# A fused adaptive-mix and grouped-FFN kernel: turning the gathered rows in TensorE's transpose mode, in four 128 by 128 blocks a tile

### What is the reference?

```python
# x: (32, 64, 1024)   cond_128: (32, 128)
h   = gelu(cond @ W0 + b0);  h = gelu(h @ W1 + b1)
att = softmax(h @ W2 + b2)                              # (32, 8)
agg_w = einsum('bk,koi->boi', att, weight[..., 0])      # one 64x64 mix of channels for each b
agg_b = att @ bias_k
mixed = einsum('boi,bih->boh', agg_w, x) + agg_b[:, :, None]

t = mixed.reshape(2048, 1024)[:, perm].reshape(2048, 16, 64)
t = gelu(einsum('bhd,hdm->bhm', t, up))                 # 16 heads, 64 -> 256
t = einsum('bhm,hmd->bhd', t, down)                     # 256 -> 64
out = x + t.reshape(2048, 1024)[:, unperm].reshape(32, 64, 1024)
```

### Which lines change?

`trans` no longer issues 16 float32 products of 64x64 with an identity on the four quadrants of the array. It issues four `transpose` operations, each of a whole 128x128 block: 128 features by the 128 tokens of two neighbouring batches. The data stay the operand that is given as stationary, and the identity, now 128x128, the one that streams. The block's 128 tokens land in the 128 partitions, so that the two batches of a block lie in the two partition halves, as `mix` wants them; `xp` is laid out as (pair, head, feature) in place of (half, half, pair by feature). `trans` still writes two PSUM banks of 256 columns. The copies move the same 128x512 elements, `mix` reads the same 64 adjacent columns of `xp` for each product, and all waits, signals and the order of stages stay.

```diff
-        xp = sb("xp", [P, 2, 2, HALF])
+        xp = sb("xp", [P, 2, PAIRS, HEADS, DH])
...
-                nc.vector.tensor_copy(xp[:, r % 2, :, :], ps[:, ZB:ZB + 2, 0:HALF]).then_inc(s_xp, 1)
+                nc.vector.tensor_copy(xp[:, r % 2, :, :, :].rearrange("p (b a) j d -> p b (a j d)", b=2), ps[:, ZB:ZB + 2, 0:HALF]).then_inc(s_xp, 1)
...
                 for a in range(PAIRS):
-                    for i in range(2):
-                        for j in range(2):
-                            last = nc.tensor.matmul(ps[half(j), bank + i, a * DH:(a + 1) * DH],
-                                                    g[half(i), c, q, (2 * a + j) * CH:(2 * a + j + 1) * CH],
-                                                    cond[half(i), C_ID + i * DH:C_ID + (i + 1) * DH],
-                                                    start=True, stop=True)
+                    last = nc.tensor.transpose(ps[:, bank + a // 2, (a % 2) * P:(a % 2 + 1) * P],
+                                               g[:, c, q, 2 * a * CH:(2 * a + 2) * CH],
+                                               cond[:, C_ID:C_ID + P])
                 last.then_inc(s_trans, 1)
...
                             last = nc.tensor.matmul(ps[half(j), ZB + h, HALF + a * CH:HALF + (a + 1) * CH],
-                                                    xp[half(h), r % 2, j, a * DH:(a + 1) * DH],
+                                                    xp[half(h), r % 2, a, j, :],
                                                     mix_w[half(h), pair, :],
                                                     start=True, stop=True)
```

More of the change, by code:

```diff
@@ L215, in _ @@
             act.wait_ge(s_trans, 1)
-            nc.scalar.activation(xp[:, 0, :, :], ps[:, ZB:ZB + 2, 0:HALF], ACT.Copy).then_inc(s_xp, 1)
+            nc.scalar.activation(xp[:, 0, :, :, :].rearrange("p (b a) j d -> p b (a j d)", b=2), ps[:, ZB:ZB + 2, 0:HALF], ACT.Copy).then_inc(s_xp, 1)
             act.wait_ge(s_aggw, 1)
@@ L222, in _ @@
             act.wait_ge(s_trans, 2)
-            nc.scalar.activation(xp[:, 1, :, :], ps[:, HB + 2:HB + 4, 0:HALF], ACT.Copy).then_inc(s_xp, 1)
+            nc.scalar.activation(xp[:, 1, :, :, :].rearrange("p (b a) j d -> p b (a j d)", b=2), ps[:, HB + 2:HB + 4, 0:HALF], ACT.Copy).then_inc(s_xp, 1)
             def take_rest():
```

### Where does the old version spend its time?

One profiled execution on the slowest core, in us unless ns is written; L12 is line 12 of the kernel. 1 busy time (PEld: TensorE's weight loads), 2 busy tenths in 40 slices (PEclk: granted clock), 3 DMA queues, 4 the chain that ended last, 5 costly groups with the idle time before them and its releaser, 6 DMA issues.

```text
span 159.3 us, 6881 instructions
## 1 busy us (share of the span) xinstructions
PE 149.9 (94%) x3159; PEld 90.8 (57%) x3159; DVE 83.2 (52%) x138; ACT 70.6 (44%) x79; POOL 46.8 (29%) x53
## 2 busy tenths in 40 slices
PE   7787999999999999999999999999999999999950
PEld 6654645566556666566666566665566665664320
DVE  1243165555566556665555566556655555664330
ACT  3855533444444443333444444433334444444500
POOL 3772004444443441122222222211222222222240
PEclk9999999999999999999999999999999999999999
DMA  4677449977777773211111101111111111011131
GB/s 114 162 238 251 136 126 318 359 263 263 266 228 244 256 232 113 72 66 70 70 70 66 56 33 51 70 70 66 70 70 70 66 70 64 35 43 70 66 132 66
DMA packets 7612, 20.51 MB, mean 129 GB/s; under 512 B 1184, under 2 KB 3616, under 8 KB 7584
## 3 DMA queue, kind: packets, MB, share of 16 engines
q0 software_dynamic: 4352, 16.78, 30.4%
q1 hardware_dynamic: 3088, 3.29, 6.8%
q10 hardware_dynamic: 144, 0.00, 0.1%
HBM read 11.67 MB, written 8.40 MB: 126 GB/s over the span
## 4 chain that ended last, share of the span: by engine, by line
PE 91%; ACT 2%; DVE 1%; issue 1%; POOLq 1%; POOL 1%; DVEq 0%
PE ps L462 36%; PE ps L483 33%; PE ps L438 9%; PE ps L416 8%; PE ps L340 2%; PE ps L492 1%; PE ps L381 1%; ACT L211 1%; POOLq L46 1%; ACT hid L240 1%; POOL out L189 1%; DVE g L318 0%; DVE t L299 0%; PE ps L364 0%; PE ps L394 0%
## 5 line engine op out<-in xcount | busy, mean ns | idle before, releaser
L240 ACT ACTIVATE hid<-ps 128x1024 f32<-128x1024 f32 x64 | 62.2, 1022 | 75.4 <-PE ps L462 75.4
L462 PE MATMUL ps<-t,up_w 64*64 64x512 f32 x512 | 63.4, 590 | 1.0 <-DVE t L299 0.7
L189 POOL DMA_INDIRECT out<-g,idx x32 | 30.9, 965 | 101.0 <-DVE g L312 98.6
L483 PE MATMUL ps<-hid,dn 64*64 64x512 f32 x480 | 58.7, 590 | 0.0
L312 DVE TENSOR_TENSOR g<-ps,g 128x512 f32<-128x512 f32 x60 | 41.2, 687 | 26.5 <-PE ps L483 26.5
L285 DVE COPY xp<-ps 128x512 f32<-128x512 f32 x30 | 20.8, 692 | 29.7 <-PE ps L416 29.7
L416 PEld LDWEIGHTS ps<-cond,g 64*64 64x64 f32 x1024 | 24.5, 134 | 13.9 <-issue 10.5
L438 PEld LDWEIGHTS ps<-mix_w,xp 64*64 64x64 f32 x1024 | 24.4, 134 | 13.7 <-issue 8.0
L462 PEld LDWEIGHTS ps<-t,up_w 64*64 64x64 f32 x512 | 22.1, 134 | 14.8 <-issue 14.8
L483 PEld LDWEIGHTS ps<-hid,dn 64*64 64x64 f32 x480 | 20.8, 134 | 13.8 <-issue 12.8
L299 DVE TENSOR_TENSOR t<-ps,mix_b 128x512 f32<-128x512 f32 x32 | 21.9, 683 | 5.4 <-PE ps L438 5.4
(11 more groups left out here) (42 smaller groups left out, 17.8 us busy)
## 6 DMA issues: line engine op xcount, KB each, us to landing
mix_b<-bias_dram SPq DMA_DIRECT2D x3, 256.0 KB, 3.9
up_w<-up_l SPq DMA_DIRECT2D x1, 512.0 KB
dn<-down_l SPq DMA_DIRECT2D x1, 512.0 KB, 6.6
out<-g,idx POOLq DMA_INDIRECT x32, 2.8
up_w<-up_l SPq DMA_DIRECT2D x2, 128.0 KB, 3.4
dn<-down_l SPq DMA_DIRECT2D x2, 128.0 KB, 5.0
up_w<-up_l SPq DMA_DIRECT2D x1, 256.0 KB, 2.8
dn<-down_l SPq DMA_DIRECT2D x1, 256.0 KB, 3.1
```

The costliest lines, as they stand in the source:

```text
L189: pool.indirect_dma_start(out=out, out_offset=bass.IndirectOffsetOnAxis(ap=idx[:, c, q:q + 1], axis=0), in_=g[:, c, q, :], in_offset=None) ...
L240: nc.scalar.activation(hid[:, r % 2, c, :, :], ps[:, HB + 2 * c:HB + 2 * c + 2, :], ACT.Gelu).then_inc(s_gelu, 1)
L462: last = nc.tensor.matmul(ps[half(j), HB + 2 * n + e, :], up_w[half(e), c, n * P + j * DH:n * P + (j + 1) * DH], t[half(e), r % 2, :], sta ...
L483: last = nc.tensor.matmul(ps[half(e), YB + i, :], dn[half(i), c, e, n, :], hid[half(i), r % 2, n, e, :], start=(n == 0), stop=(n == MC - 1))
```

### How long did it take before?

| what | value |
|---|---|
| time, median of 3 | 161.61 us (161.48 to 164.68) |
| profiled execution | 161.38 us, span 159.3 us |
| PE busy | 149.9 us, 94% of the span |
| PE weight loads | 90.8 us (they overlap the matmuls) |
| VectorE / ScalarE / GpSimd busy | 83.2 / 70.6 / 46.8 us |
| mean granted TensorE clock | 0.998 of full speed |

### What was expected?

The prediction took TensorE to bound the steady loop. From 161.6 us it subtracted 7 us gained in trans and added 2 us for array switches, giving 156.6 us, with a range of 154 to 166.

### What happened to the run time?

Slower: a run takes 4.4% more time than it did.

The kernel after takes 168.70 us (median of 4, 168.48 to 169.27) against 162.35 us before (median of 4, 161.48 to 164.68). One run of the kernel before, the one of 164.68 us, was slow and is left out of the ratio, which is 1.0435, with a 95% interval of 1.0389 to 1.0481. The change makes the kernel slower by about 4%. The profiled execution took 168.48 us, with a span of 166.4 us, which is 7.1 us more than before.

The account below looks back on a forecast made before the run.

Parts of the forecast that it names:

- TensorE bounds the loop: Steady loop: TensorE's four stages take 4.38 us a tile, 140 of 161.6 us; trans's change reaches the end about 32 times.
- VectorE keeps its slack: Final addition before down: about 0.6 us of slack against a gain of 0.2, so VectorE should not become the last.
- A block passes at the pace of a bfloat16 product: In trans: one record a float32 block at 0.056 us, four in 0.22 us, so the tile gains 0.22 us.
- The expected 7 us: Whole loop: the total gain from trans at 0.22 us a tile, 7 us in all.
- The row of bfloat16 products: Profile row at the start, taken as nearest: 128 by 128 products, 18 weight loads in 1.01 us, 0.056 us each.
- Each change between quadrants and whole array costs 0.03 us: Around trans, twice a tile: an estimated 0.03 us a switch, 2 us in all; no row showed the price.
- The prediction's own case for a slower kernel: Trans takes 0.45 us plus two switches of 0.06, kernel 165.5 us; chance of slower by over 2% was 0.26.
- the two reasons given: In trans: a float32 block needs two records, or its 128-column load is not hidden, so it costs twice 0.056 us or more.

### Why was the prediction wrong?

The main cause: each tile now leaves the four 64x64 quadrants of TensorE for the whole array and comes back, and each of the two changes leaves it without columns to stream for about 0.15 us, since the next stage's first weight load does not run under the last products of the stage before. The blocks themselves save nothing against that: four take 0.43 us, the 16 products took 0.44. A tile takes 4.65 us in place of 4.37, and the loop's 29 tiles of 0.28 us are 8 us. With the rows turned by the old products, and only one 8-column pass on the whole array put ahead of them, the kernel took 169.51 us against 161.19, and a tile 4.64 us; with four such short passes on the quadrants it took 163.61 us.

- **TensorE bounds the loop, and what trans gains or loses goes to the end: right.** Before and after, the chain of waits through the loop holds nothing but the four stages of TensorE, and 0.28 us a tile came through in full. The prediction multiplied by 32 tiles; 29 of them have their trans in the loop.
- **VectorE keeps its slack: right.** It was busy 83.2 us before and after, and no stage of the loop waited for it. After the change, the final addition that down waits for ended at 92.67 us, and down began at 93.42.
- **A block passes at the pace of a bfloat16 product, 0.056 us, so that four take 0.22 us and the tile gains 0.22: wrong.** A float32 block is one record, as assumed, but its 128 columns take 0.11 us, and four take 0.43 us, what the 16 quadrant products took (0.44 us). The expected 7 us were never there. With blocks of half as many streamed columns, on two row halves of the array, trans fell from 0.59 to 0.39 us a tile and the kernel to 162.84 us, so it is the streaming of float32 columns that sets the pace. The row of bfloat16 products was the wrong neighbour: the same trace held up's float32 records, whose 512 columns take 0.43 us, which for 128 columns makes 0.11.
- **Each change between quadrants and whole array costs 0.03 us, 2 us in all: wrong, five times too small.** The runs show about 0.15 us for each. The prediction gave 0.03 as an estimate and said that no row showed the price; the trace of the kernel before held one, for another pair of modes, shown below. In the trace after, the first block's weights load 0.09 us after up's columns are in, where before the change trans loaded 0.43 us ahead of its first product. The Trainium skill names such a drain on the page TensorEngine Tiling (Array Packing), under Key Properties: a change of the tiling mode, unlike a mere change of tile, drains TensorE. This case's traces agree, and give it the size of 0.15 us. The Trainium skill also says, under Restrictions on the page TensorEngine Tiling (Array Packing), that column tiling rules out transpose mode on float32 input. By that the transposes had to leave the quadrants; no run here tried transpose mode on the quadrants.
- **The prediction's own case for a slower kernel had the right two terms, one of them too small.** It put a block at twice 0.056 us or more and a change at 0.06 us, for 165.5 us (these terms on 32 tiles make 165.8). The 0.11 us a block came true as a number, but for neither of the two reasons given: a block is one record and not two, and the loads of the later blocks do run under the block before. The change was under half of what was measured; the kernel took 168.7 us.
- **The start-up was left out of the sum.** It gave back 1.1 us: the loop begins at 16.09 us in place of 17.17. In the kernel before, one up record waits 0.37 us for nothing that the profile shows, shortly before the loop; that wait is missing after. What it is was not tried, and the rest of the 1.1 us was not traced either.

The price of a change could have been read before. At the last step of the start-up, TensorE goes from products on 128x64 tiles (L381) to `mix` on the quadrants (L438):

```profile
16.75 0.50 PE L381 MATMUL ps<-att_sel,cond 128*64 128x192 f32 x4
16.91 0.33 PE L381 MATMUL ps<-att_sel,cond 128*64 128x192 f32 x2
17.17 0.56 PEld L438 LDWEIGHTS ps<-mix_w,xp 64*64 64x64 f32 x32 [0.28 <-issue]
17.17 0.27 PE L438 MATMUL ps<-mix_w,xp 64*64 64x64 f32 x1
```

The L381 pairs follow each other by 0.16 us (16.75, 16.91), so the columns of the last pair are in at about 17.07. The load of `mix` starts 0.10 us later, having waited for nothing that the profile shows, and the first record is 0.05 us longer than its usual 0.22. That is the same gap of 0.15 us.

Transpose mode did what it is for. On the whole array the same four blocks as plain float32 products took 184.57 us, and trans 1.09 us a tile in place of 0.59. But before the change the turning ran on four quadrants at once, and that had bought as much already.

### What carries over to other kernels?

Look at which part of the array the neighbours of a changed stage use. In this loop, which runs on tiles of the array, a stage on the whole array paid about 0.15 us on entering and again on leaving, so that it would have needed more than 0.3 us of gain at each visit. Such stages might be gathered, to change less often; no run here tried that. Price a new pass from the row with the same data type and the same streamed columns, and compare it with the time that all parallel tiles together take, not with one product.

### What did the runs show of the hardware?

- Float32 transposes of 128x128 blocks, one record each, follow each other by 0.11 us; a record is 0.27 us long, since records overlap. A plain float32 product of the same block makes two records and costs 0.125 us more a block than the transpose (1.09 less 0.59 us, over four).
- Going from 64x64 quadrants to two 64x128 row halves costs about what going to the whole array costs: down behind it takes 1.88 us on the chain in both, and 1.72 us where the quadrants are never left between the two.
- Four extra products of 8 columns on the quadrants are not free, although each takes one quadrant for a moment: 0.06 us a tile, 1.7 us for the loop's 29 tiles (the kernel's time rose by 2.4 us).
